# Two-layer cross-attention on one core: products of two adjacent first-layer units issued together with outputs one slot later, four staging tiles in the setup, query slices first in the queue

### What does this kernel compute?

```python
# layer 0: HEADS = 20, DHEAD = 64, INNER = 1280, DIM = 160
q = (x @ wq).reshape(B, N, HEADS, DHEAD).transpose(0, 2, 1, 3)
k = (ctx @ wk).reshape(B, M, HEADS, DHEAD).transpose(0, 2, 1, 3)
v = (ctx @ wv).reshape(B, M, HEADS, DHEAD).transpose(0, 2, 1, 3)
attn = softmax(jnp.einsum('bhid,bhjd->bhij', q, k) * SCALE)
out = jnp.einsum('bhij,bhjd->bhid', attn, v).transpose(0, 2, 1, 3).reshape(B, N, INNER) @ wo + bo
...
n = layer_norm(x, ln1_g, ln1_b);  x = x + attention(n, n, a1_wq, ...)
n = layer_norm(x, ln2_g, ln2_b);  x = x + attention(n, context, a2_wq, ...)
x = geglu_ff(layer_norm(x, ln3_g, ln3_b), ...) + x
...
# layer 1: text attention, image attention with a similarity term, then
out = (text_out + ip_out) @ W_out + b_out + residual
```

### What does the change do?

- The PV products of a layer-0 unit with an even number, whose next slot holds the following layer-0 unit, are issued one slot later, right before those of that following unit; the output projections of both then come a slot after that, together. The tile PTs has three buffers instead of two.
- In a slot of TensorE the output projections now stand ahead of the PV products.
- The second matmul of the final projection (kind "y") takes all 128 rows, with a zero-filled weight tile w_rest, instead of rows 96 to 128.
- The setup block has four staging tiles: SE and the three tiles of `later`. All loads go ahead in the queue, ahead of the copies back; the third piece of the first query weight has a temporary of its own; part of the subtractions and the memsets of kx are on GpSimd; the memset of qk stands at the start.
- In the loop the LATER pieces begin at slot 0 instead of -8 and come every second slot. The first output weight has its own semaphore and is issued at slot -2, behind the query slices; the other plain weights follow at slot 1.
- hT lies in the first tile of `later`, and lt has a tile of its own. A few slots of feed-forward, q1, k1 and vip jobs move by 1 to 3.

```diff
--- before.py
+++ after.py
@@ -45,13 +45,13 @@
     LAST_L1_SLOT = list(range(4, 14)) + list(range(20, 30))
     L0_SLOT = [s for s in range(STEP) if s not in L1_SLOT]
     NORM_SLOT = {(0, 0): -12, (0, 1): -2, (1, 0): 25, (1, 1): 40, (2, 0): 52, (2, 1): 65, (3, 0): 60, (3, 1): 71}
-    FF_SLOT = [55, 55, 55, 55, 55, 68, 68, 68, 68, 68]
-    Q1_SLOT = [62, 74]
+    FF_SLOT = [56, 56, 56, 56, 56, 68, 68, 68, 68, 68]
+    Q1_SLOT = [62, 73]
     PREP_SLOT = [23, 30]
-    LATER_SLOT, SPLIT_LAG, COPY_LAG = -8, 2, 3
+    LATER_SLOT, PLAIN_SLOT, SPLIT_LAG, COPY_LAG = 0, -2, 2, 3
     SLICE_SLOT = {"kc": 14, "vc": 14}
-    VIP_SLOT = 55
-    K1_SLOT = (54, 58)
+    VIP_SLOT = 58
+    K1_SLOT = (52, 58)
 
     PT_LAG, PV_LAG, OUT_LAG = 1, 2, 3
     CTX1_SLOT = {0: 59, 1: 65, 2: 82, 3: 89}
@@ -85,6 +85,7 @@
         w_kip = sb("w_kip", [128, 2, C])
         w_vip = sb("w_vip", [128, 2, C])
         w_out = sb("w_out", [128, C])
+        w_rest = sb("w_rest", [128, C])
         small = sb("small", [128, C])
         ln_g = sb("ln_g", [128, 3, C])
         ln_b = sb("ln_b", [128, 3, C])
@@ -119,14 +120,15 @@
 
         kx = [sb("kx0", [128, 2, 2, HB * T]), sb("kx1", [128, NP, 2, HB * T])]
         SE = sb("SE", [128, 4, 512])
-        PTs = sb("PTs", [128, 2, 512])
+        PTs = sb("PTs", [128, 3, 512])
         OTs = sb("OTs", [128, 2, HT])
         mx = sb("mx", [128, 2, 4])
         sums = sb("sums", [128, 2, 4])
         rs = sb("rs", [128, 2, 4])
-        hT = sb("hT", [128, F, HT])
         later = sb("later", [128, 3, INNER])
-        lt = hT[:, 0:2, :].rearrange("p a b -> p (a b)")[:, 0:HB * C].rearrange("p (b c) -> p b c", c=C)
+
+        hT = later[:, 0, :].rearrange("p (t n) -> p t n", t=F)
+        lt = sb("lt", [128, HB, C])
         pick = sb("pick", [GB * NIP, GB, H * NIP])
         vip_sb = sb("vip_sb", [GB * NIP, C])
         ipTs = sb("ipTs", [H * NIP, 128])
@@ -163,7 +165,9 @@
             return ctx.enter_context(nc.semaphore(name))
 
 
-        stage_in = [sem("stage_in0"), sem("stage_in1")]
+        stage_in = [sem(f"stage_in{i}") for i in range(4)]
+        wo_in = sem("wo_in")
+        low_used = sem("low_used")
         stage_used = sem("stage_used")
         plain_in = sem("plain_in")
         hi_done = sem("hi_done")
@@ -174,7 +178,8 @@
 
 
 
-        TEMP = [q1st_full[:, 0:INNER], q1st_full[:, INNER:2 * INNER]]
+        TEMP = [q1st_full[:, 0:INNER], q1st_full[:, INNER:2 * INNER],
+                vc_slice[:, :, :, :, :].rearrange("p i c h n -> p (i c h n)")[:, 0:INNER]]
 
         def copied_to(split, term, n):
             return split.rearrange("p k n -> k p n"), term.rearrange("k (p n) -> k p n", n=n)
@@ -186,7 +191,7 @@
             w, q = D[f"L0_xattn_a{a + 1}_wq"], q_split[a]
             return [([(w[0:128, :], 0, 128)], TEMP[0], TEMP[1], INNER,
                      [copied_to(q[:, :, 0, :], TEMP[0], 128), copied_to(q[:, :, 1, :], TEMP[1], 128)]),
-                    (rest_of(w), TEMP[0], None, INNER, [copied_to(q[:, :, 2, :], TEMP[0], 128)])]
+                    (rest_of(w), TEMP[2 - 2 * a], None, INNER, [copied_to(q[:, :, 2, :], TEMP[2 - 2 * a], 128)])]
 
         def own_parts(name, tiles):
             w = D[name]
@@ -202,13 +207,14 @@
 
         q0 = q_parts(0)
         SPLITS = q0[0:1] + own_parts("L0_xattn_a1_wk", w_k0) + q0[1:2] + own_parts("L0_xattn_a1_wv", w_v0)
+        RESTS = [i for i, x in enumerate(SPLITS) if x[2] is None]
         LATER = context_parts("L0_xattn_a2_wk", kc_split, 128) + q_parts(1) + context_parts("L0_xattn_a2_wv", vc_split, 256)
         LATER += own_parts("L0_xattn_ff_w1", w_1) + own_parts("L1_xattn_W_q", w_q1)
         for name, tile in (("L1_xattn_W_k", w_k1), ("L1_xattn_W_v", w_v1)):
             for c in range(2):
                 LATER.append(([(D[name][128 * c:128 * c + 128, :], 0, 128)], tile[:, c, 0, :], tile[:, c, 1, :], C, []))
 
-        stage = [SE[:, 0:3, :].rearrange("p a b -> p (a b)"), qk[:, :, :, :].rearrange("p a i b -> p (a i b)")]
+        stage = [SE[:, 0:3, :].rearrange("p a b -> p (a b)")] + [later[:, i, :] for i in range(3)]
 
         EARLY, PLAIN = [], []
         for a, w in enumerate(("L0_xattn_a1_wo", "L0_xattn_a2_wo")):
@@ -217,7 +223,7 @@
         for w, t in (("L1_xattn_W_k_ip", w_kip), ("L1_xattn_W_v_ip", w_vip)):
             PLAIN.append((t[:, :, :], D[w].rearrange("(c k) n -> k c n", k=128)))
         PLAIN.append((w_out[:, :], D["L1_xattn_W_out"][0:128, :]))
-        PLAIN.append((small[96:128, :], D["L1_xattn_W_out"][128:C, :]))
+        PLAIN.append((w_rest[96:128, :], D["L1_xattn_W_out"][128:C, :]))
         for k in range(3):
             EARLY.append((ln_g[:, k, :], D[f"L0_xattn_ln{k + 1}_g"].partition_broadcast(128)))
             EARLY.append((ln_b[:, k, :], D[f"L0_xattn_ln{k + 1}_b"].partition_broadcast(128)))
@@ -229,47 +235,47 @@
         with nc.Block() as block:
             @block.sync
             def _(sp):
-                for i, (parts, _, _, n, _) in enumerate(SPLITS + [((), None, None, 0, ())] * 2):
-                    if i >= 2:
-                        sp.wait_ge(stage_used, i - 1)
-                        for dst, src in SPLITS[i - 2][4]:
-                            sp.dma_start(dst, src.bitcast(fp32)).then_inc(copied, 16)
-                    for src, p0, p1 in parts:
-                        sp.dma_start(stage[i % 2][p0:p1, 0:n], src).then_inc(stage_in[i % 2], 16)
-                    if i == 1:
-                        for dst, src in EARLY:
-                            sp.dma_start(dst, src, allow_slow_non_contiguous=True).then_inc(early_in, 16)
+                def load(i):
+                    for src, p0, p1 in SPLITS[i][0]:
+                        sp.dma_start(stage[i % 4][p0:p1, 0:INNER], src).then_inc(stage_in[i % 4], 16)
+
+                for i in range(4):
+                    load(i)
+                for dst, src in EARLY:
+                    sp.dma_start(dst, src, allow_slow_non_contiguous=True).then_inc(early_in, 16)
+                for i in range(len(SPLITS)):
+                    sp.wait_ge(stage_used, i + 1)
+                    if i in RESTS:
+                        sp.wait_ge(low_used, RESTS.index(i) + 1)
+                    if i + 4 < len(SPLITS):
+                        load(i + 4)
+                    for dst, src in SPLITS[i][4]:
+                        sp.dma_start(dst, src.bitcast(fp32)).then_inc(copied, 16)
                 sp.wait_ge(early_in, 16 * len(EARLY))
                 sp.wait_ge(copied, 16 * sum(len(x[4]) for x in SPLITS))
 
             @block.scalar
             def _(act):
-                count, copies = [0, 0], 0
-                for i, (parts, hi, lo, n, out_copies) in enumerate(SPLITS):
-                    count[i % 2] += 16 * len(parts)
-                    if out_copies and copies:
-                        act.wait_ge(copied, 16 * copies)
-                    copies += len(out_copies)
-                    act.wait_ge(stage_in[i % 2], count[i % 2])
-                    nc.scalar.activation(hi, stage[i % 2][:, 0:n], mybir.ActivationFunctionType.Copy)\
+                count = [0, 0, 0, 0]
+                for i, (parts, hi, lo, n, _) in enumerate(SPLITS):
+                    count[i % 4] += 16 * len(parts)
+                    act.wait_ge(stage_in[i % 4], count[i % 4])
+                    nc.scalar.activation(hi, stage[i % 4][:, 0:n], mybir.ActivationFunctionType.Copy)\
                         .then_inc(hi_done, 1)
 
             @block.vector
             def _(dve):
                 nc.vector.memset(gv[:, :, :, :], 1.0)
-                nc.vector.memset(kx[0][:, :, :, :], 0.0)
-                nc.vector.memset(kx[1][:, :, :, :], 0.0)
+                nc.vector.memset(qk[:, :, :, :], 0.0)
                 for i, (parts, hi, lo, n, _) in enumerate(SPLITS):
-                    s = stage[i % 2]
+                    s = stage[i % 4]
                     dve.wait_ge(hi_done, i + 1)
                     if lo is not None:
                         nc.vector.tensor_tensor(lo, s[:, 0:n], hi.bitcast(fp32), ALU.subtract).then_inc(stage_used, 1)
                     else:
-                        nc.vector.tensor_tensor(hi[M:2 * M], s[M:2 * M, 0:n], hi[M:2 * M].bitcast(fp32), ALU.subtract)
-                        nc.vector.tensor_tensor(hi[3 * M:4 * M], s[3 * M:4 * M, 0:n], hi[3 * M:4 * M].bitcast(fp32),
-                                                ALU.subtract).then_inc(stage_used, 1)
+                        nc.vector.tensor_tensor(hi[M:2 * M], s[M:2 * M, 0:n], hi[M:2 * M].bitcast(fp32), ALU.subtract)\
+                            .then_inc(stage_used, 1)
                 dve.wait_ge(stage_used, len(SPLITS))
-                nc.vector.memset(qk[:, :, :, :], 0.0)
 
             @block.gpsimd
             def _(pool):
@@ -283,6 +289,7 @@
 
                 g.memset(p_half[:, :], 0.5)
                 g.memset(p_mhalf[:, :], -0.5)
+                g.memset(w_rest[:, :], 0.0)
                 done(g.memset(cin[:, :, :], 0.0))
```

(65 more changed lines are left out.)

### What does the profiler show before the change?

One profiled execution on the slowest core, in us unless ns is written; L12 is line 12 of the kernel. 1 busy time (PEld: TensorE's weight loads), 2 busy tenths in 40 slices (PEclk: granted clock), 3 DMA queues, 4 the chain that ended last, 5 costly groups with the idle time before them and its releaser, 6 DMA issues.

```text
span 3980.5 us, 88581 instructions
## 1 busy us (share of the span) xinstructions
PE 3739.4 (94%) x29632; PEld 3369.5 (85%) x29632; DVE 2467.3 (62%) x7790; ACT 2681.3 (67%) x8309; POOL 1335.4 (34%) x1655
## 2 busy tenths in 40 slices
PE   1799999999999999999999999999999999999988
PEld 0688888989888898888889888898888889888877
DVE  3546666675666667666665666666566665666645
ACT  1667767677676767767676776767667676776754
POOL 1224333243333424333332333324333342333323
PEclk9999999999999999999999999999999999999996
DMA  7341322313232231322314132231322213132220
GB/s 205 89 124 49 105 64 75 99 42 114 60 92 75 59 111 45 112 59 84 88 43 120 49 101 67 73 99 45 109 61 88 81 48 119 48 103 64 70 70 11
DMA packets 222441, 320.56 MB, mean 81 GB/s; under 512 B 31440, under 2 KB 179248, under 8 KB 222000
## 3 DMA queue, kind: packets, MB, share of 16 engines
q1 hardware_dynamic: 222000, 314.91, 27.1%
HBM read 275.18 MB, written 14.42 MB: 73 GB/s over the span
## 4 chain that ended last, share of the span: by engine, by line
PE 72%; DVE 10%; ACT 10%; issue 4%; POOL 2%; DMA 1%; SPq 0%; ACTq 0%; DVEq 0%
PE PS L714 10%; PE PW L694 9%; PE PV L750 8%; PE PT L736 8%; PE PG L572 6%; PE PG L564 4%; PE PG L547 4%; ACT SE L880 4%; PE PV L760 3%; PE PG L550 3%; PE PG L549 3%; PE PG L548 3%; PE PG L640 2%; ACT qk L806 2%; DVE sums L1088 2%
## 5 line engine op out<-in xcount | busy, mean ns | idle before, releaser
L1234 POOL TENSOR_TENSOR SE<-SE,rs 128x512 f32<-128x512 f32 (+1 forms) x640 | 557.7, 871 | 1913.9 <-DVE rs L1093 1913.9
L880 ACT ACTIVATE SE<-PS,mx 128x128 f32<-128x128 f32 (+2 forms) x3840 | 982.0, 346 | 208.2 <-DVE qq L1117 139.7
L1088 DVE TENSOR_REDUCE sums<-SE 128x4 f32<-128x512 f32 (+1 forms) x640 | 366.9, 573 | 462.6 <-ACT SE L880 459.1
L866 ACT ACTIVATE PTs<-PT 128x512 f32<-128x512 f32 (+2 forms) x960 | 575.4, 599 | 92.3 <-PE PT L736 72.3
L736 PE MATMUL PT<-ident,SE 128*128 128x128 f32 (+2 forms) x3840 | 590.9, 277 | 28.8 <-POOL SE L1234 28.6
L1077 DVE TENSOR_REDUCE mx<-PS 128x4 f32<-128x512 f32 (+2 forms) x960 | 502.5, 523 | 98.5 <-PE PS L714 82.8
L736 PEld LDWEIGHTS PT<-ident,SE 128*128 128x128 f32 (+2 forms) x3840 | 476.6, 146 | 50.9 <-POOL SE L1234 37.6
L694 PE MATMUL PW<-w_o,OTs 128*128 128x160 f32 x2560 | 505.9, 320 | 1.0 <-ACT OTs L858 1.0
L1226 POOL TENSOR_TENSOR n<-qq,p_half 128x4 f32<-128x4 f32 x320 | 323.5, 1011 | 456.7 <-DVE qq L1117 456.6
L694 PEld LDWEIGHTS PW<-w_o,OTs 128*128 128x128 f32 x2560 | 366.6, 190 | 75.8 <-issue 74.0
L750 PE MATMUL PV<-PTs,v_sb 128*64 128x128 f32 (+1 forms) x5120 | 425.8, 288 | 0.0
(11 more groups left out here) (200 smaller groups left out, 7869.0 us busy)
## 6 DMA issues: line engine op xcount, KB each, us to landing
q_slice<-q_split SPq DMA_DIRECT2D x640, 192.0 KB, 2.4
vc_slice<-vc_split SPq DMA_DIRECT2D x160, 512.0 KB, 3.6
kc_slice<-kc_split SPq DMA_DIRECT2D x160, 256.0 KB, 2.7
q1st<-q_hi SPq DMA_DIRECT2D x320, 32.0 KB, 1.9
k1st<-k_hi SPq DMA_DIRECT2D x160, 38.5 KB, 1.9
xres<-in_x_dram SPq DMA_DIRECT2D x32, 160.0 KB, 2.3
q1st<-q_lo SPq DMA_DIRECT2D x160, 32.0 KB, 1.9
out_dram<-x SPq DMA_DIRECT2D x64, 80.0 KB, 1.6
```

The source lines that it names most:

```text
L866: a_(PTs[0:J, place % 2, :], PT[0:J, :], ACT.Copy).then_inc(S["pts_done"], 1)
L880: last = a_(SE[:, place % 4, J * i:J * i + J], PS[place % 2][:, step * i:step * i + J], ACT.Exp, bias=mx[:, place % 2, i:i + 1])
L1088: v.tensor_reduce(sums[:, n % 2, :], SE[:, place % 4, 0:4 * J].rearrange("p (i j) -> p i j", j=J), AX, ALU.add)\
L1234: gp.tensor_tensor(e, e, rs[:, n % 2, :].unsqueeze(2).to_broadcast([128, 4, J]), ALU.mult)\
```

### What were the times without the change?

| | |
|---|---|
| measured time, median of 3 runs | 3989.46 us (3987.18 to 3990.53) |
| the profiled execution's own time | 3982.39 us |
| its span | 3980.5 us |
| busy share of the span: PE, PE weight loads | 94%, 85% |
| busy share: DVE, ACT, POOL | 62%, 67%, 34% |
| mean granted TensorE clock | 0.98 of full speed |

### What did the forecast say?

TensorE was taken to bound the steady stretch (busy 3032 of 3120 us), setup and split-weight waits the first 150 us. Gains of 54, 15 and 50 us sum to 119, less 12 for waits: 3882 us, range 3825 to 3935.

### What happened to the run time?

Faster: a run takes 2.4% less time than it did.

| | before | after |
|---|---|---|
| measured time, median of 4 runs | 3988.32 us | 3891.77 us (3890.88 to 3897.69) |
| ratio of after to before | | 0.9763, 95% interval 0.9746 to 0.9780 |
| profiled execution, its own time | 3982.39 us, span 3980.5 us | 3897.69 us, span 3895.9 us |

The kernel is 96.6 us faster. The profiled execution of after lies 6 us above its median, so the traces show 84.6 us of it.

The account below looks back on a forecast made before the run.

Parts of the forecast that it names:

- The cost of entering and leaving the 64-column products: Layer-0 PV blocks on TensorE: each of 224 pairs drops one entry and one exit, about 0.24 us, 54 us in all.
- What pairing gives back: Waits on softmax and on PV banks, since two outputs fall on ScalarE in one slot: 12 us taken off the gain.
- The start: First 150 us: setup with loads ahead saves about 15 us, attention no longer behind six splits with copies about 35, together 50.
- The full-height final matmul: Final projection's short matmul, 0.46 us for two instructions: full height takes 0.2 to 0.3 us less, 64 times, about 15 us.
- The way in which the prediction saw the time end slower: Bank and probability waits idle TensorE 0.5 us a pair above the saving, splits stall query slices: about 4020 us, chance 0.04.

### Why was the prediction right, and where its terms were off?

The prediction was 3882 us with a range of 3825 to 3935; 3891.8 us was measured. The main cause of the gain is the one it named first: the matmuls whose weights have 64 columns, the products of probabilities and values, stand in blocks of sixteen in place of eight, so that entries into and exits from that form are saved. With the output projections still paired but the products apart, the kernel took 3941.6 us, 51 us more than the changed kernel by the ratios to the kernel before (0.9891 against 0.9763), and the same work between two fixed points of the program, the first and the last scores against the context, took 51.6 us more (3635.6 against 3584.0 us; 3646.2 us before).

The times between fixed points are of one profiled execution each, and the part of it in which TensorE was granted only 1.2 of its 2.4 GHz differs from one to the next: 44 us before, 31 us in the changed kernel. As an estimate, from matmuls of 256 columns that start 0.21 us apart at that level and 0.12 us apart at the full one, about half of a difference in this part stands in the time. It is named below where it matters.

**The cost of entering and leaving the 64-column products: right.** The prediction read 0.10 us for the way in and 0.14 us for the way out, from where the next matmul starts against the pitch inside a block: 0.24 us a pair, 54 us for 224 pairs. Between the two fixed points lie 216 pairs, and 51.6 / 216 is 0.239 us; the intervals of the two ratios leave some 10 us of room in the 51, so the agreement to a hundredth is luck. The Trainium skill, TensorEngine Tiling (Array Packing), section Key Properties, says that changing the tiling mode, not just the tile, drains the TensorE. The traces agree so far as a change of form costs time, whether by a drain they do not show: the block of sixteen holds TensorE 1.03 us and two blocks of eight 1.18 us, with one entry fewer besides.

**What pairing gives back: right in kind, 12 us forecast, about 17 measured.** The prediction took off 12 us for waits, since two outputs fall on ScalarE in one slot. Pairing the outputs alone made the kernel 16.8 us slower between the fixed points than no pairing at all (16 us in the timed runs, with intervals that overlap), 12.9 us of it idle time of TensorE, which over the whole kernel waited longer for keys and queries from ScalarE (52.9 against 46.2 us, and 18.0 against 6.4 us for context keys) and for probabilities (40.8 against 35.1 us). So products and outputs pull in opposite directions: 51.6 gained, 16.8 paid, 34.8 us net; taking the whole pairing away cost 35 us in the timed runs (3925.3 us). The kernel without pairing had 51 us at the lower clock, against 31 us in the changed kernel and 34 us with the outputs alone paired; by the estimate, that makes up 10 of the 34.8 us and hides 8 us of what the later outputs cost. That it is the bunched copies of ScalarE that make the keys late was not tested by itself.

**The start: the mis-sized term.** The prediction gave it 50 us, 15 for the setup block and 35 for attention that no longer stands behind the splits of the remaining weights. The work up to a fixed point in slot 34 of the first group came 19.8 us earlier. With the splits put back in front of the loop the kernel took 3906.7 us, 18 us more (0.9807 against 0.9763) and 15.3 us more up to that point; the other 4.5 us are the new setup block's, together with all else that the change does that early, in place of 15. The prediction counted the stall in front of attention and took it as gone. The trace shows that a part of it was moved: the first scores start 36.8 us earlier (49.4 against 86.2 us), and 17 us of that are lost again by slot 34. There ScalarE waits five times in its own stream for split pieces to be copied back to DRAM (10.9, 7.4 and 4.9 us between 60 and 150 us), and exponentials and keys stand behind it; this cause is read from the trace, and no run took it away. Between 80 and 130 us TensorE was busy 25.4 of 50 us at a granted clock of 0.67.

**The slots of the other jobs: left out.** The prediction said nothing of the moves by 1 to 3 slots of the feed-forward, query, key and image-value jobs. With the old slots the changed kernel took 3924.1 us, 33 us more (0.9845 against 0.9763), about as much as without the pairing. TensorE then waits 18.0 us in all, about once a group, for the second layer's keys from GpSimd, against 1.5 us with the new slots. Those waits, most of them 0.97 us long, account for half of the loss. The other half is the clock: right behind most of them TensorE was granted 1.2 GHz for a while, so that between the fixed points it worked 61 us at that level in place of 31 us, and its busy time rose by 13.8 us. Without pairing the same work takes 29.4 us less with the new slots and the other parts than before (3646.2 against 3616.8 us), 9.5 us of which are the full-height matmul as measured below, so 19.9 us are left for slots and the third buffer together. How much of this the third buffer carries was not tried.

**The full-height final matmul: the size holds, the working only in part.** The prediction had 0.2 to 0.3 us less each time, about 15 us in all. The two matmuls take 0.68 us in place of 0.83, so 0.15 us less, 64 times. The short matmul put back cost 9.5 us over the same work and 20 us (3911.2 us, 0.9812 against 0.9763) in the timed runs. But TensorE's idle time fell by 16.9 us as its busy time rose by 26.4: the work that the full height saves comes back for the most part as waits, and 8 of the 9.5 us are by the estimate the clock (48 against 31 us at the lower level). Why the clock was lower with the short matmul is not shown.

**The order of outputs and products: no effect shown.** Without pairing, the new and the old order gave 3925.3 and 3929.5 us, ratios 0.9851 and 0.9861 with overlapping intervals; an effect of some 10 us would not have been seen.

**The sum** came out within 10 us in part by luck, because its misses cancel: the start was 30 us short of its 50 and pairing, net, 7 us short of 42, while the slots, not counted, gave 20 us or more. The way in which the prediction saw the time end slower, idle time of 0.5 us a pair above the saving, did not come about: TensorE's idle time rose 28.6 us over the whole stretch, its busy time fell 90.8 us.

The middle of the kernel, between the fixed points, adds up in these runs: 51.6 (products together) - 16.8 (outputs later) - 2.0 (order) + 9.5 (full-height matmul) + 19.9 (slots and third buffer) = 62.2 us. The last term is what remains, not a measurement of its own, so that the sum closes proves nothing about the terms; the clock alone can put a term off by up to 15 us.

### What carries over to other kernels?

Where TensorE is the bound and alternates between full matmuls and ones with 64-column weights, read the time from the start of the last matmul of a block to the next instruction and compare it with the pitch inside; times the number of blocks saved, that priced the gain here within the noise of the runs. Then ask what must be delayed to bring blocks together: here the delayed outputs gave back 17 of 52 us. Moving a few small jobs by one to three slots was worth about as much as the whole rearrangement, because a short wait once a group was paid twice, as idle time and as lower clock behind it; so look at the granted clock of two traces before their busy times are compared. A stall ahead of the first useful work does not all vanish when it is moved into the loop, if the engine that waits is one that the loop needs; take the gain at a fixed point well behind the start, not at the first instruction.

### What did the runs show of the hardware?

- A matmul over 32 rows is not cheaper than one over 128, and its surroundings are dearer: the short one of the final projection held 0.46 us with 0.37 us before it, the full one 0.41 us with 0.27 us before it. The Trainium skill, TensorE: Matmul & The Clock Gate, section Why this matters for your kernels, says that a single K=32 matmul takes the same time as one with K=128; here, between full-height neighbours, it costs more.
- In the changed kernel's start, TensorE worked in short bursts between waits and its granted clock was 0.67 from 80 to 130 us (a mix of 1.2 and 2.4 GHz), after 0.98 in the 20 us before, in which it was busy 15.5 us. Up to the fixed point the same work took it 99.9 us busy in place of 95.1 us. Work started earlier but in pieces ran, in part, at the lower level.
- A wait of 0.97 us in an otherwise busy stretch can be followed by the lower clock level. In the kernel with the old job slots the granted clock was 0.50 from 1040 to 1042 us, right behind such a wait, and matmuls of 256 columns started 0.21 us apart in place of 0.12. Not every such wait had this behind it.
